# Four mixing-and-expert layers on one core: six blocks and two sides of 32 graphs, or one block and three sides of 16, 24 and 24

## The chip, the cores and the metric

The kernel runs on one core of a Trainium2 chip, in one launch. The metric is the device time of one execution in microseconds (us). Five engines matter: PE (TensorE, matmuls), DVE (VectorE), ACT (ScalarE), POOL (GpSimd) and SP (SyncE, which here only issues DMAs). PE's clock has two levels, 1.2 and 2.4 GHz; the profile gives the mean that was granted as a share of the higher one (0.97 is nearly always 2.4 GHz, 0.5 is always 1.2 GHz).

## The reference

64 graphs of 128 nodes with 128 features pass through four layers. A layer mixes within each graph (an attention whose mask is the graph's adjacency matrix), then sends each node (a token; there are 8192) to its best experts of eight, each a two-layer network, and adds the weighted result to the input. Cut to what matters:

```
for k in 0..3:
    h = mixing_k(layernorm(x), adj)         # per graph: scores 128x128, mask, softmax, times values
    xf = layernorm(h)                       # 8192 x 128
    logits = xf @ Wg + bg                   # 8 experts; layers 0, 2, 3 take the best two, layer 1 the best one
    y = sum over chosen e of  w_e * ( act(xf @ W1[e] + b1[e]) @ W2[e] + b2[e] )
    x = x + y                               # layer 1: non-finite values replaced, 1280 tokens per expert at most
```

The hidden width is 512 in layers 0 to 2 and 256 in layer 3; the activation is Gelu in layers 0 and 3 and Relu in 1 and 2. Layer 0's mixing has two more linear maps and three normalisations, layer 3's has four scores, chosen by four kinds of edges. Nothing of a layer can be mixed for a graph until both expert results of all its 128 tokens are there.

## The kernel before, in words

The 64 graphs are eight *halves* of 8 graphs; a half is two *blocks* (`u`) of 4 graphs, and a block is 128 partitions by 512 columns, four 128x128 squares. The program is six blocks in a row: `setup`, `mix0` to `mix3` (a layer each), `finish`. Each ends in a barrier of all engines (`Sems.end`).

Within a layer `run_slots` (L135) goes through ten *slots*. In slot s half s is in stage F (load, residual, normalisation, projections), half s-1 in stage B (scores, softmax), half s-2 in stage C (values, output, routing). So the mixing takes ten slots for eight halves. Into this order `Woven` puts the experts' instructions at planned times, in slots.

Routing (`route_rows_dve`, `route_pool`): each token gets a row number within its expert's list, and POOL writes the token (128 features, its weight, its destination: 130 floats) with an indirect DMA into `routed_rows` in memory, 128 tokens at a time (L523, 448 of them). A plan (`plan_pe`, `plan_dve`, from L741) then turns the eight counts into a table of *tiles* of 128 rows, one expert each.

The experts (`Experts`, from L834) take the tiles of one *side* of 32 graphs: 72 tiles (40 in layer 1). Side 0 is run "ahead", in slots 6.25 to 10 of its own layer; side 1 "behind", in slots 0 to 4 of the next layer (`AHEAD`, `BEHIND`, L1033; numbers are tiles per slot). Side 1 of layer 3 is left for `finish`: 72 tiles with no mixing beside them. Four tiles are a *quad*:

```
q loads:  s.dma_start(X.row[q % 4][:, i, :], R.xbuf[self.side][bass.ds(r[i], P), :])   # SP, 4 x 65 KB
L885      pe.transpose(X.xy[...], X.row[...])             # 4 per quad
L895      pe.matmul(X.hid[...], X.w[...], X.xT[...])      # 4 per tile (2 in layer 3)
L907      pe.matmul(y, X.hT[...], R.wall[...])            # 4 per tile (2 in layer 3)
L909      pe.matmul(y, R.ones_b[0:3, :], R.ball[...])     # the bias b2, 3 rows in bf16, 1 per tile
L973      v.tensor_tensor(y, g4(X.xy[q % 2]), wide(row[:, :, P]), ALU.mult)   # times the token's weight
L1000     g.indirect_dma_start(R.ybuf[...], ...)          # POOL: 4 scatters per quad, 64 KB each
```

The scatter puts each result at its token's place, twice per token. In the next layer SP loads both results of a block with one DMA (`load_y`, L567, 512 KB), POOL adds them (L1318), and DVE adds the sum to the input (`residual_dve`). POOL also turns the adjacency into masks (L1545; L1678 for layer 3's kinds), and DVE puts -1e30 where an edge is missing.

## Time and profile before

| | before |
|---|---|
| median of the runs, us (3 runs) | 2404.79 (2400.05 to 2405.34) |
| profiled execution, us | 2400.93 |
| its span, us | 2399.0 |
| mean granted PE clock | 0.836 |
| PE, DVE, ACT, POOL busy, us | 1719.0, 1297.5, 1160.6, 1242.2 |

The span is the time from the first to the last recorded instruction of the profiled execution; 1.9 us of that execution lie outside it. Busy times are sums over each engine's instructions, and a busy PE at the lower clock takes twice as long for the same matmul.

### The profile page before, as it was taken

Reading aid. Unit: us, or ns where it says so; the run is one execution under the profiler, and the core shown is the slowest. Engines: PE = TensorE matmul, PEld = TensorE weight load, DVE = VectorE, ACT = ScalarE, POOL = GpSimd, SP = SyncE. Lnnn points to the kernel's source line nnn. Section 1 sums busy time; section 2 is a strip of 40 time slices with the busy share of each in tenths; the row PEclk is TensorE's granted clock in tenths of the full one; section 3 lists DMA queues with packets and bytes.
Section 4 is the critical chain, followed back from the end, with each engine's and each line's share of the span. In section 5 each row is a group of like instructions: output and inputs, shape, how many; then the busy total and the mean of one; then the engine's idle time right before and its main releaser. Section 6 shows DMA issues by size and latency. Waiting matters only on the chain. (4 is left out here: it accounts for less than half of the span.)

```text
span 2399.0 us, 42892 instructions
## 1 busy us (share of the span) xinstructions
PE 1719.0 (72%) x12013; PEld 1506.1 (63%) x12013; DVE 1297.5 (54%) x5154; ACT 1160.6 (48%) x3446; POOL 1242.2 (52%) x1156
## 2 busy tenths in 40 slices
PE   1566579895688866785688359991999836884692
PEld 1455468784677754675677258881988735773582
DVE  3798966552344428653576576451456567652242
ACT  0454466563365544553466246650667644652241
POOL 2043525456343444335456556665556775677365
PEclk9776679897898986898899569995999966887696
DMA  4112211121421215211322432223222152232355
GB/s 121 45 45 71 66 38 58 54 71 48 140 82 53 64 53 185 72 58 45 117 88 65 150 88 68 81 70 107 77 87 74 61 180 63 80 87 66 88 156 189
DMA packets 185935, 204.51 MB, mean 85 GB/s; under 512 B 40268, under 2 KB 131309, under 8 KB 185706
## 3 DMA queue, kind: packets, MB, share of 16 engines
q1 hardware_dynamic: 143466, 121.52, 17.7%
q0 software_dynamic: 30720, 59.27, 7.3%
q10 hardware_dynamic: 11520, 20.98, 2.4%
q8 instruction: 105, 1.72, 0.3%
q14 instruction: 124, 1.02, 0.1%
...
## 5 line engine op out<-in xcount | busy, mean ns | idle before, releaser
L1000 POOL DMA_INDIRECT expert_rows<-sb_x_y,sb_x_dest x512 | 511.9, 1000 | 669.2 <-DVE sb_x_y L973 534.0
L940 ACT ACTIVATE sb_x_hT<-hid,sb_wall 128x128 f32<-128x128 f32 x1760 | 511.4, 374 | 567.6 <-PE hid L895 558.0
L523 POOL DMA_INDIRECT routed_rows<-sb_send,sb_slot x448 | 445.6, 995 | 284.0 <-DVE sb_send L506 152.4
L895 PE MATMUL hid<-sb_x_xT,sb_x_w 128*128 128x128 f32 x3520 | 545.7, 297 | 27.5 <-DVE sb_x_w L965 20.9
L907 PE MATMUL xy<-sb_wall,sb_x_hT 128*128 x3520 | 501.7, 284 | 27.5 <-ACT sb_x_hT L940 18.3
L965 DVE COPY sb_x_w<-sb_wall 128x512 f32 (+1 forms) x512 | 235.7, 467 | 506.9 <-PE hid L895 450.5
L895 PEld LDWEIGHTS hid<-sb_x_xT,sb_x_w 128*128 128x128 f32 x3520 | 461.5, 202 | 60.8 <-issue 27.7
L907 PEld LDWEIGHTS xy<-sb_wall,sb_x_hT 128*128 128x128 f32 x3520 | 453.0, 199 | 34.6 <-issue 34.0
L646 PE MATMUL ps<-sb_const,sb_xn 128*128 128x128 f32 x384 | 69.3, 330 | 196.3 <-DVE sb_xn L239 174.7
L646 PEld LDWEIGHTS ps<-sb_const,sb_xn 128*128 128x128 f32 x384 | 51.8, 167 | 206.2 <-issue 106.3
L934 ACT ACTIVATE sb_x_xT<-xy 128x512 f32<-128x512 f32 x128 | 78.5, 613 | 210.8 <-PE xy L885 210.2
L885 PE MATMUL xy<-sb_const,sb_x_row 128*128 128x128 f32 x512 | 85.3, 294 | 129.3 <-DMA sb_x_row<-routed_rows 129.3
L885 PEld LDWEIGHTS xy<-sb_const,sb_x_row 128*128 128x128 f32 x512 | 66.4, 153 | 130.5 <-issue 130.5
L909 PE MATMUL xy<-sb_ball,sb_ones_b 3*128 x512 | 116.3, 227 | 0.0
L705 ACT ACTIVATE sb_pr<-sb_sc,sb_softmax 128x128 f32<-128x128 f32 x256 | 98.9, 393 | 18.3 <-DVE sb_softmax L695 18.2
L683 ACT ACTIVATE sb_tT<-ps 128x512 f32<-128x512 f32 x160 | 91.3, 607 | 31.0 <-PE ps L646 20.0
L972 DVE CAST sb_x_dest<-sb_x_row 128x4 int32<-128x4 f32 x128 | 25.7, 201 | 132.9 <-PE xy L909 73.9
L1318 POOL TENSOR_TENSOR sb_yin<-sb_yin 128x512 f32<-128x512 f32 x48 | 60.9, 1287 | 68.2 <-DMA sb_yin<-expert_rows 68.0
L211 DVE BATCH_NORM_STATS2 sb_stats<-sb_xw 128x6 f32<-128x128 f32 x448 | 95.9, 280 | 0.3
L635 PE MATMUL ps<-sb_const,sb_pr 128*128 128x128 f32 x256 | 55.8, 364 | 54.2 <-ACT sb_pr L705 38.2
L973 DVE TENSOR_TENSOR sb_x_y<-xy,sb_x_row 128x512 f32<-128x512 f32 x128 | 87.3, 682 | 0.0
L909 PEld LDWEIGHTS xy<-sb_ball,sb_ones_b 3*128 3x128 bf16 x512 | 46.6, 91 | 64.3 <-issue 5.6
...
## 6 DMA issues: line engine op xcount, KB each, us to landing
sb_x_row<-routed_rows SPq DMA_DIRECT2D x512, 65.0 KB
sb_yin<-expert_rows SPq DMA_DIRECT2D x48, 512.0 KB, 6.1
...
expert_rows<-sb_x_y,sb_x_dest POOLq DMA_INDIRECT x512
routed_rows<-sb_send,sb_slot POOLq DMA_INDIRECT x448, 2.3
```

What stands on the lines that cost most here:

```text
L211: last = v.bn_stats(st[:, j, :], tile)
L523: g.indirect_dma_start(R.xbuf[T.side], bass.IndirectOffsetOnAxis(ap=R.slot[:, c, u * GB + j:u * GB + j + 1], axis=0), R.send[u][:, c, j, : ...
L646: last = pe.transpose(R.ps[u][:, g * P:(g + 1) * P], src[u][:, g * P:(g + 1) * P], R.ident)
L683: a.activation(dst[u], R.ps[u], func, bias=bias, scale=scale, alpha=alpha).then_inc(S[out], 1)
L705: last = a.activation(R.pr[u][:, g * P:(g + 1) * P], R.sc[u][:, g * P:(g + 1) * P], ACT.Exp, bias=R.nmx[:, c:c + 1], accum_out=R.sm[:, c:c ...
L885: last = pe.transpose(X.xy[(q + 1) % 2][:, i * P:(i + 1) * P], X.row[q % 4][:, i, 0:P], R.ident)
L895: last = pe.matmul(X.hid[n % 2][:, cs], X.w[n % 3][:, cs], X.xT[q % 2][:, t:t + P], start=True, stop=True)
L907: pe.matmul(y, X.hT[n % 2][:, c * P:(c + 1) * P], R.wall[:, bass.ds(e * self.WB + (self.H + c * P), P)], start=(c == 0), stop=False)
L909: last = pe.matmul(y, R.ones_b[0:3, :], R.ball[0:3, bass.ds(e * P, P)], start=False, stop=True)
L940: last = a.activation(X.hT[n % 2][:, cs], X.hid[n % 2][:, cs], func, bias=R.wall[:, bass.ds(e * self.WB + (self.WC + c), 1)])
L965: v.tensor_copy(X.w[n % 3][:, 0:self.H], R.wall[:, bass.ds(e * self.WB, self.H)]).then_inc(S[sem + "w"], 1)
L1000: g.indirect_dma_start(R.ybuf[k % 2][self.side][0:SIDE_TOKENS * TOPK[k], :], bass.IndirectOffsetOnAxis(ap=X.dest[q % 2][:, i:i + 1], axis= ...
```

## The change

The six blocks become one. The generators of all halves of all layers, five times eight (the fifth "layer" only adds the last results and stores the output), are put in one order by planned time, `Woven.run`; half n of layer k begins at slot 8k+n, so that the layers follow each other at eight slots instead of ten. There is no barrier between them.

The sides are three, of two, three and three halves (`SIDE`). Each side of each layer has a window of slots for its tiles (`WINDOWS`, in slots after the layer's start): 40, 56 and 56 tiles (24, 32 and 32 in layer 1), 544 in all where there were 512. A side's tiles start about a slot after its last half was routed. The experts' weights of the next layer are loaded at slot 12.45 of a layer, after its last window.

Results are no longer scattered. DVE adds b2 to each result tile (544 additions of 128x128; the bias matmul is gone), SP stores a quad with one DMA of 256 KB where it stands, and in the next layer POOL gathers the rows of a half's tokens with indirect DMAs (`gather_pool`, L486: 16 per half, 8 where one expert is taken), half a slot ahead of the half. DVE multiplies by the token's weight and adds (`residual_dve`, 256 operations of 128x128). The routed rows lose weight and destination (128 floats). The plan also makes a table of the gathered rows' places (`slot_y`).

Besides: the mask of layers 0 to 2 is added on PE (a bf16 matmul, `hide`), layer 3's kinds are made on DVE, the normalisation has 13 small operations instead of 18, layer 0's last scale with the addition of its input, and the repair of layer 1's results, stand on POOL.

On PE the order shows the end of layer 0. Before, the last of side 0's tiles (L907, L909) is followed by the block's end (a branch), the next block's preparation of layer 1's weights (L2032 to L2038) and only then the first rows of side 1 (L885):

```order
L909 MATMUL xy<-sb_ball,sb_ones_b 128x128
L1105 UNCONDITIONAL_BRANCH
L1371 UNCONDITIONAL_BRANCH
L2032 MATMUL ps<-sb_const,sb_wq 128x128
L2035 MATMUL ps<-sb_wk,sb_pr 128x128
L2036 MATMUL ps<-sb_wv,sb_pr 128x128
L2037 MATMUL ps<-sb_cols,sb_wk 128x1
L2038 MATMUL ps<-sb_cols,sb_wv 128x1
L885 MATMUL xy<-sb_const,sb_x_row 128x128 x4
```

Now layer 0's tile matmuls (L868 down, L856 up) stand on both sides of the transposes of layer 1's normalised graphs (L599):

```order
L868 MATMUL xy<-sb_wall,sb_x_hT 128x128
L599 MATMUL ps<-sb_const,sb_xn 128x128 x8
L856 MATMUL hid<-sb_x_xT,sb_x_w 128x128 x4
L868 ISA
L868 MATMUL xy<-sb_wall,sb_x_hT 128x128
```

No branch stands between the layers any more, and the mixing of one layer is woven into tiles of the one before.

On POOL, before, within layer 2 (`mix2`): scatters (L1000), the tests for non-finite results of layer 1 (L1486, L1487) and routes (L523):

```order
L1000 DMA expert_rows<-sb_x_y,sb_x_dest 8192x128 x8
L1486 TENSOR_SCALAR sb_yin<-sb_yin 128x512
L1487 TENSOR_SCALAR sb_yin<-sb_yin 128x512
L1486 TENSOR_SCALAR sb_yin<-sb_yin 128x512
L1487 TENSOR_SCALAR sb_yin<-sb_yin 128x512
L523 DMA routed_rows<-sb_send,sb_slot 33920x130 x16
L1000 DMA expert_rows<-sb_x_y,sb_x_dest 8192x128 x20
L523 DMA routed_rows<-sb_send,sb_slot 33920x130 x16
L1000 DMA expert_rows<-sb_x_y,sb_x_dest 8192x128 x16
```

Now, from the last half of layer 2 into layer 3: a mask (L544), gathers (L486), the weighting and repair of layer 1's results (L1323 to L1328), routes (L469):

```order
L544 TENSOR_SCALAR sb_mask<-sb_adj 128x512 x2
L486 DMA sb_yin<-expert_rows,sb_slot_y 128x128 x8
L1323 TENSOR_TENSOR sb_yin<-sb_yin,sb_wts 128x512 x2
L1327 TENSOR_SCALAR sb_yin<-sb_yin 128x512
L1328 TENSOR_SCALAR sb_yin<-sb_yin 128x512
L1327 TENSOR_SCALAR sb_yin<-sb_yin 128x512
L1328 TENSOR_SCALAR sb_yin<-sb_yin 128x512
L469 DMA routed_rows<-sb_send,sb_slot 26624x128 x16
L486 DMA sb_yin<-expert_rows,sb_slot_y 128x128 x16
```

The scatters between the routes are gone, and gathers stand in their place, a fixed number per half: 8 for top-1 results and 16 for top-2 ones.

The diff, cut:

```diff
+GT = 2 * HG
+LAYERS = 4
+HALVES = GRAPHS // HG
...
-TILES = [-(-(SIDE_TOKENS * k // P + E - 1) // IDS) * IDS for k in TOPK]
...
+SIDE = [0, 0, 1, 1, 1, 2, 2, 2]
...
+TILES = [[-(-(n * k // P + E - 1) // IDS) * IDS for n in SIDE_TOKENS] for k in TOPK]
...
+WINDOWS = [[(4.35, 6.9), (7.35, 9.4), (10.35, 12.4)]] + [[(4.85, 6.9), (7.35, 9.4), (10.35, 12.4)]] * 2 + [[(4.85, 6.9), (7.35, 9.2), (10.3, 12.2)]]
...
+FINISH = [(31.65, 32.0), (32.1, 32.9), (33.3, 33.6), (33.95, 34.25), (34.3, 34.6), (36.3, 36.6), (36.65, 36.95), (37.0, 37.3)]
...
+def route_pool(g, S, T, R):
+
     g.wait_ge(S["routed"], T.half)
     for u in T.us:
-        for c in range(TOPK[k]):
+        g.wait_ge(*either(S, T, "send_ready", u))
+        for c in range(TOPK[T.k]):
             for j in range(GB):
-                g.indirect_dma_start(R.xbuf[T.side], bass.IndirectOffsetOnAxis(ap=R.slot[:, c, u * GB + j:u * GB + j + 1], axis=0),
-                                     R.send[u][:, c, j, :], None).then_inc(S[f"sent{u}"], 16)
-
-
...
+def gather_pool(g, S, T, R):
...
+    k = T.k - 1
+    R.tiles.stored(g, S, k, T.side)
+    g.wait_ge(S["placed"], k * SIDES + T.side + 1)
+    for u in T.us:
+        if T.old:
+            g.wait_ge(S["y_used"], T.block[u] - U)
+        y = R.yin[u][:, 0:GB * TOPK[k] * P].rearrange("p (g c d) -> p g c d", g=GB, c=TOPK[k])
+        for j in range(GB):
+            for c in range(TOPK[k]):
+                n = T.n * HG + (u - T.us[0]) * GB + j
+                g.indirect_dma_start(y[:, j, c, :], None, R.ybuf[k % 2][T.side][0:TILES[k][T.side] * P, :],
+                                     bass.IndirectOffsetOnAxis(ap=R.slot_y[:, c, n:n + 1], axis=0)).then_inc(S[f"y{u}"], 16)
...
+def residual_dve(v, S, T, R):
+
+    k = T.k - 1
...
-        n = TOPK[k - 1]
         v.wait_ge(S[f"x{u}"], T.loaded)
-        if T.it:
-            v.wait_ge(S[f"stored{u}"], T.loaded - 16)
-        v.wait_ge(S["finite" if n == 1 else "y_sum"], T.block[u])
-        y = R.yin[u][:, 0:GB * n * P].rearrange("p (g k d) -> p g k d", g=GB, k=n)
-        v.tensor_tensor(g4(R.xw[u]), g4(R.xin[u]), y[:, :, 0, :], ALU.add).then_inc(S["y_used"], 1)
...
+    if TOPK[k] == 1:
+        for u in T.us:
+            chain.wait(R.finite_at[u])
+            v.tensor_tensor(R.xw[u], R.xin[u], R.yin[u][:, 0:BC], ALU.add).then_inc(S["y_used"], 1)
+    else:
+        first = {}
+        for c in range(2):
+            for u in T.us:
+                y = R.yin[u].rearrange("p (g c d) -> p g c d", g=GB, c=2)
+                if c == 0:
+                    gathered(v, S, T, u)
+                else:
+                    chain.wait(first[u])
+                if k == 3:
+                    last = v.tensor_tensor(g4(R.xw[u]), g4((R.xin, R.xw)[c][u]), y[:, :, c, :], ALU.add)
+                else:
+                    for g in range(GB):
+                        n = T.n * HG + (u - T.us[0]) * GB + g
+                        cs = slice(g * P, (g + 1) * P)
+                        last = v.scalar_tensor_tensor(R.xw[u][:, cs], y[:, g, c, :], R.w[:, c, n:n + 1], (R.xin, R.xw)[c][u][:, cs],
+                                                      ALU.mult, ALU.add)
+                if c == 0:
+                    first[u] = chain.done(last)
+                else:
+                    last.then_inc(S["y_used"], 1)
     v.wait_ge(S["y_used"], T.last)
...
-            for c in range(self.NC):
-                pe.matmul(y, X.hT[n % 2][:, c * P:(c + 1) * P], R.wall[:, bass.ds(e * self.WB + (self.H + c * P), P)],
-                          start=(c == 0), stop=False)
-            last = pe.matmul(y, R.ones_b[0:3, :], R.ball[0:3, bass.ds(e * P, P)], start=False, stop=True)
+            for c in range(Y.NC):
+                last = pe.matmul(y, X.hT[n % 2][:, c * P:(c + 1) * P], R.wall[:, bass.ds(e * Y.WB + (Y.H + c * P), P)],
+                                 start=(c == 0), stop=(c == Y.NC - 1))
             if n % QUAD == QUAD - 1:
-                last.then_inc(S[sem + "y_ps"], 1)
...
-        def result(q):
-            row, dest, y = X.row[q % 4], X.dest[q % 2], X.y[q % 2]
-            v.wait_ge(S[sem + "y_ps"], q + 1)
+                v.wait_ge(S["h_ps"], n - 2)
+            v.tensor_copy(X.w[n % 3][:, 0:Y.H], R.wall[:, bass.ds(e * Y.WB, Y.H)]).then_inc(S["w"], 1)
+
+        def result(Y, q, e):
+            v.wait_ge(S["y_ps"], q + 1)
             if q >= 2:
-                v.wait_ge(S[f"{sem}out{q % 2}"], 16 * QUAD * (q // 2))
-            v.tensor_copy(dest, row[:, :, P + 1])
-            v.tensor_tensor(y, g4(X.xy[q % 2]), wide(row[:, :, P]), ALU.mult).then_inc(S[sem + "y"], 1)
...
-    def run_pool(self, g, S):
-        R, X, sem, Q, k = self.R, self.R.X, self.sem, self.quads, self.k
-
-        def scatter(q):
-            g.wait_ge(S[sem + "y"], q + 1)
+                self.y_stored(v, S, q - 2)
             for i in range(QUAD):
-                g.indirect_dma_start(R.ybuf[k % 2][self.side][0:SIDE_TOKENS * TOPK[k], :],
-                                     bass.IndirectOffsetOnAxis(ap=X.dest[q % 2][:, i:i + 1], axis=0), X.y[q % 2][:, i, :], None,
-                                     bounds_check=SIDE_TOKENS * TOPK[k] - 1, oob_is_err=False).then_inc(S[f"{sem}out{q % 2}"], 16)
...
+        def load(Y, q):
+            r = self.rows_of(s, Y, q)
             if q >= 4:
-                s.wait_ge(S[sem + "y"], q - 3)
+                s.wait_ge(S["rT_ps"], q - 3)
             for i in range(QUAD):
-                s.dma_start(X.row[q % 4][:, i, :], R.xbuf[self.side][bass.ds(r[i], P), :]).then_inc(S[f"{sem}rows{q % 4}"], 16)
...
-BEHIND = {1: [20, 18, 18, 16], 2: [11, 10, 10, 9], 3: [20, 18, 18, 16], 4: [72]}
-AHEAD = {0: [16, 16, 20, 20], 1: [8, 10, 11, 11], 2: [16, 16, 20, 20], 3: [16, 16, 20, 20]}
...
+        def store(Y, q):
+            s.wait_ge(S["y"], q + 1)
+            to = R.ybuf[Y.k % 2][Y.side][(q - Y.q0) * QUAD * P:(q - Y.q0 + 1) * QUAD * P, :]
+            s.dma_start(to.rearrange("(i p) d -> p i d", p=P), X.y[q % 2]).then_inc(S[f"yst{q % 4}"], 16)
...
+        for Y in self.streams:
+            yield Y.start - 0.1
+            s.wait_ge(S["table"], Y.no)
...
-def y_sum_pool(g, S, T, R):
-
-    for u in T.us:
-        y = R.yin[u][:, 0:2 * BC].rearrange("p (g k d) -> p g k d", g=GB, k=2)
-        g.wait_ge(S[f"y{u}"], T.loaded)
-        g.tensor_tensor(y[:, :, 0, :], y[:, :, 0, :], y[:, :, 1, :], ALU.add).then_inc(S["y_sum"], 1)
...
+    def pool(self, g):
+        S, T, R = self.S, self.T, self.R
+        yield T.h - 0.65
+        self.masks(g)
+        yield T.h - 0.5
+        gather_pool(g, S, T, R)
+        yield T.h - 0.2
+        self.cleaned(g)
+        yield T.h + 2.82
+        route_pool(g, S, T, R)
...
-        R.xbuf = [nc.dram_tensor(f"routed_rows{side}", (XROWS, ROW), F32, kind="Internal").ap() for side in range(2)]
-        R.ybuf = [[nc.dram_tensor(f"expert_rows{n}{side}", (TOKENS, P), F32, kind="Internal").ap() for side in range(2)] for n in range(2)]
+        R.xbuf = [nc.dram_tensor(f"routed_rows{side}", (XROWS, P), F32, kind="Internal").ap() for side in range(SIDES)]
+        R.ybuf = [[nc.dram_tensor(f"expert_rows{n}{side}", (TMAX * P, P), F32, kind="Internal").ap() for side in range(SIDES)] for n in range(2)]
...
-        steps = [lambda: setup(nc, R, D), lambda: mix0(nc, R), lambda: mix1(nc, R), lambda: mix2(nc, R), lambda: mix3(nc, R),
-                 lambda: finish(nc, R)]
-        for step in steps[:phases]:
-            step()
...
+        halves = [MIXES[h // HALVES](R, S, Half(h)) for h in range((LAYERS + 1) * HALVES)]
...
+        with nc.Block() as block:
+            @block.sync
+            def _(s):
+                Woven(W.sync(s, S), *[m.sync(s) for m in halves], *[plan_sync(s, S, R, T) for T in lasts], R.tiles.run_sync(s, S)).run()
+
+            @block.gpsimd
+            def _(g):
+                Woven(W.start_pool(g, S), *[m.pool(g) for m in halves]).run()
+
+            @block.tensor
+            def _(pe):
+                Woven(W.start_pe(pe, S), *[m.pe(pe) for m in halves], R.tiles.run_pe(pe, S)).run()
```

## Rows read from the trace of the kernel before

**Rows 1.** The page: busy time, share of the span and instructions of each engine.
```profile
PE 1719.0 (72%) x12013; PEld 1506.1 (63%) x12013; DVE 1297.5 (54%) x5154; ACT 1160.6 (48%) x3446; POOL 1242.2 (52%) x1156
```

**Rows 2.** Six stretches: length; PE, PEld, DVE, ACT, POOL busy; PEclk; DMA; GB/s.
```profile
38.00:280.00 242.00, 149.27 (x784) 117.87 (x785) 199.93 (x963) 116.17 (x302) 89.15 (x74) 0.76 0.22 69
670.00:890.00 220.00, 186.44 (x1311) 163.02 (x1310) 97.03 (x358) 127.75 (x377) 88.15 (x84) 0.91 0.20 61
1115.00:1150.00 35.00, 1.19 (x4) 0.92 (x4) 3.25 (x10) 0.00 (x0) 13.93 (x14) 0.55 0.25 78
1420.00:1620.00 200.00, 186.64 (x1476) 169.79 (x1477) 106.65 (x422) 120.30 (x399) 119.06 (x118) 0.97 0.25 71
1660.00:1890.00 230.00, 199.83 (x1592) 183.48 (x1593) 127.86 (x423) 139.75 (x440) 137.16 (x117) 0.94 0.30 93
2350.00:2399.00 49.00, 4.73 (x33) 3.79 (x32) 10.10 (x14) 2.10 (x7) 23.78 (x21) 0.58 0.52 189
```

**Rows 3.** Row maxima of the mixing, one per half: first and last start, by stretch.
```profile
L695 DVE TENSOR_SCALAR sb_softmax<-sb_softmax x5: 171/172/173, 61.5 to 227.6; 128x8 f32<-128x8 f32 x5
...
L695 DVE TENSOR_SCALAR sb_softmax<-sb_softmax x2: 170/170/171, 1373.3 to 1410.6; 128x8 f32<-128x8 f32 x2
...
L695 DVE TENSOR_SCALAR sb_softmax<-sb_softmax x3: 170/171/193, 1410.6 to 1521.8; 128x8 f32<-128x8 f32 x3
...
L695 DVE TENSOR_SCALAR sb_softmax<-sb_softmax x4: 170/170/171, 676.4 to 885.2; 128x8 f32<-128x8 f32 x4
...
L695 DVE TENSOR_SCALAR sb_softmax<-sb_softmax x4: 170/171/177, 1737.0 to 1909.8; 128x8 f32<-128x8 f32 x4
```

**Rows 4.** PE in order of time: start, length, instructions; tiles of layers 2 and 3.
```profile
1500.43 0.60 PE L885 MATMUL xy<-sb_const,sb_x_row 128*128 128x128 f32 x4
1500.87 1.06 PE L907 MATMUL xy<-sb_wall,sb_x_hT 128*128 x8
...
1505.62 1.06 PE L895 MATMUL hid<-sb_x_xT,sb_x_w 128*128 128x128 f32 x8
...
1507.50 0.23 PE L909 MATMUL xy<-sb_ball,sb_ones_b 3*128 x1
1507.66 0.20 PE L347 MATMUL ps<-sb_chosen,sb_tri_b 128*128 128x64 bf16 x1
...
2310.65 0.71 PE L895 MATMUL hid<-sb_x_xT,sb_x_w 128*128 128x128 f32 x4
...
2311.90 0.71 PE L895 MATMUL hid<-sb_x_xT,sb_x_w 128*128 128x128 f32 x4
```

**Rows 5.** PE from the tile plan of layer 2 to the first rows of its experts.
```profile
1393.72 0.17 PE L750 MATMUL hid<-sb_before_b,sb_ones_b 128*128 128x8 bf16 x1
...
1424.83 0.45 PE L885 MATMUL xy<-sb_const,sb_x_row 128*128 128x128 f32 x1 [6.28 <-DMA sb_x_row<-routed_rows]
```

**Rows 6.** In order of time, the start: first layer weight issued, first normalisation.
```profile
25.91 0.35 SPq L1955 DMA_DIRECT2D sb_wq<-L_wqT  x1
...
44.63 1.64 DVE L211 BATCH_NORM_STATS2 sb_stats_ahead<-sb_xin 128x6 f32<-128x128 f32 x8
```

**Rows 7.** The two indirect DMAs of POOL: duration ns min/median/max, landing, idle before.
```profile
L1000 POOL DMA_INDIRECT expert_rows<-sb_x_y,sb_x_dest x512: 964/972/1492, 346.5 to 2365.1; - x171
...
  issue: 134.9, 443
...
L523 POOL DMA_INDIRECT routed_rows<-sb_send,sb_slot x448: 954/958/1973, 149.0 to 2212.5; - x150
...
DMA to landing us min/median/max: 2.3/2.3/4.5
```

**Rows 8.** Groups by line: busy us, mean ns, idle before.
```profile
L973 DVE TENSOR_TENSOR sb_x_y<-xy,sb_x_row 128x512 f32<-128x512 f32 x128 | 87.3, 682 | 0.0
...
L1678 POOL TENSOR_SCALAR sb_v<-sb_adj 128x512 uint8<-128x512 int32 x48 | 74.0, 1567 | 2.2 <-DMA sb_adj<-adj 2.0
```

**Rows 9.** The page, DMA issues: KB each, us to landing.
```profile
sb_yin<-expert_rows SPq DMA_DIRECT2D x48, 512.0 KB, 6.1
```

More of the change, by code:

```diff
@@ L255, in each, with ln_apply_act @@
-def each(start, end, *chains):
-    chains, part = list(chains), start
-    while chains:
-        for chain in list(chains):
-            if next(chain, chain) is chain:
-                chains.remove(chain)
-        part = min(end, part + (end - start) / 18)
-        yield part
-def late(steps, work):
-    for _ in range(steps):
-        yield
-    work()
-def ln_apply_act(a, S, T, out, x, shifted, count, ready, B):
-    if T is None:
-        return
-    a.wait_ge(S[shifted], count)
+def ln_apply_act(a, S, T, out, x, shifted, ready, B):
+    a.wait_ge(S[shifted], T.half)
@@ L293, in graphs_of @@
 def graphs_of(T, tiles):
[L294 removed]
+    return [tiles[u][:, g * P:(g + 1) * P] for u in T.us for g in range(GB)]
 class Views:
@@ L753, in plan_sync @@
-def plan_sync(s, S, R, side):
-    yield plan_time(side, 0) + 0.5
-    s.wait_ge(S["pad_table"], side + 1)
-    r = R.nc.values_load_multi_w_load_instructions(
-        R.tab_pad[side], engines=[s.engine], min_val=0, max_val=XROWS - P,
-        skip_runtime_bounds_check_because="a side has no more rows than an expert's part of the buffer holds")[1]
-    for e in range(E):
-        s.dma_start(R.xbuf[side][bass.ds(r[e], P), :], R.pad).then_inc(S["padded"], 16)
-    s.wait_ge(S["padded"], 16 * E * (side + 1))
-    for u in range(U):
-        s.wait_ge(S[f"sent{u}"], 16 * GB * TOPK[R.layer] * (TURNS // 2) * (side + 1))
@@ new lines, in plan_dve, with plan_sync @@
+    yield T.h + 2.96
+    chain.wait(at)
+    for c in range(TOPK[k]):
+        last = v.tensor_tensor(R.slot_y[:, c, n0:n1], R.slot[:, c, n0:n1], R.away[:, c, n0:n1], ALU.add)
+    last.then_inc(S["placed"], 1)
+def plan_sync(s, S, R, T):
+    yield T.h + 2.9
+    no = T.k * SIDES + T.side + 1
+    s.wait_ge(S["pad_table"], no)
+    r = R.nc.values_load_multi_w_load_instructions(
+        R.tab_pad[T.side], engines=[s.engine], min_val=0, max_val=XROWS - P,
+        skip_runtime_bounds_check_because="a side has no more rows than an expert's part of the buffer holds")[1]
+    for e in range(E):
+        s.dma_start(R.xbuf[T.side][bass.ds(r[e], P), :], R.pad).then_inc(S["padded"], 16)
@@ L1020, in run_sync @@
-        if after is not None:
-            after.idle(s, S)
-        for q in range(Q):
-            if q >= 4:
-                yield self.due(QUAD * (q - 3)) + 0.001
-            r = R.nc.values_load_multi_w_load_instructions(
-                R.tab_r[self.side][0:1, q * QUAD:(q + 1) * QUAD], engines=[s.engine], min_val=0, max_val=XROWS - P,
-                skip_runtime_bounds_check_because="a tile's first row lies in an expert's part of the buffer or in the idle rows")[1]
-            load(q, r)
```

2411 lines of the change are left out of this document (1076 added, 1335 removed).

## The prediction

> **What bounds the kernel now.** I read the page's shares first: PE is busy 72% of the span, the other engines half of it [rows 1]. A share over unlike stages says little, so the second view is the table of stretches [rows 2]. Where tiles stand beside mixing, PE is busy 85 to 93% at a clock of 0.91 to 0.97: these stretches are bound by PE. Elsewhere it is not: layer 0's slots without tiles run at 0.76, 35 us between two layers have 1.19 us of PE work at 0.55, and the last 49 us have 4.73. So PE is the scarce engine, but only where there are tiles.
>
> The work that PE must do follows from its rows in order of time [rows 4]: a full-clock tile of layer 2 takes 1507.66 - 1505.62 = 2.04 us, its bias 0.16 of that, and the transposes of a quad 0.44, or 0.11 per tile: 2.15 in all. A tile of layer 3 takes 1.25 + 0.11 = 1.36. Before, there are 368 tiles of the first kind and 144 of the second: 987 us. After, the tile without bias is 2.0 (1.2 in layer 3, where the two missing products leave the bias the same 0.16), and there are 392 and 152: 966. The change hardly lessens PE's work; what it can win is the sparse time.
>
> The third view is the row maxima of the mixing, one per half, whose spacing is the length of a slot [rows 3]: 41.5 us in layer 0 without tiles, 37.3 in layer 2 without, 55.6 with tiles in layer 2, 69.6 in layer 1 beside layer 0's (Gelu) tiles, 57.6 in layer 3.
>
> **The change part by part.** I count the new program in slots and sum it by stretch.
>
> Mixing work of PE per slot: layer 0 has 149.27 us busy at 0.76 in some 5.5 slots, 20.6 each. For the others I take off the tiles: 186.64 x 0.97 - 72 x 2.15 = 26 us in 3.6 slots of layer 2, and 199.83 x 0.94 - 70 x 2.15 = 37 in 4 slots of layer 3 [rows 2]; I take 9 per slot. The same stretches tell how much longer than PE's full-clock work a stretch with tiles is: 200 us for 181 of work is 1.10 for layer 2's own; 230 for 188 is 1.22 for layer 2's tiles beside layer 3; 220 for 170 is 1.30 for layer 0's beside layer 1. I use 1.30 for layer 0, 1.15 (between 1.10 and 1.22) for layers 1 and 2, 1.2 for layer 3.
>
> Windows, by the table in the diff:
> Layer 0: 6.65 slots, 3.2 of them in layer 0 and 3.45 in layer 1: 152 x 2.0 + 3.2 x 20.6 + 3.45 x 9 = 401, x 1.30 = 521.
> Layer 1: 6.15 slots, 88 x 2.0 + 55 = 231, x 1.15 = 266.
> Layer 2: 152 x 2.0 + 55 = 359, x 1.15 = 413.
> Layer 3, first two: 96 x 1.2 + 3.2 x 9 = 144, x 1.2 = 173; the last 56 tiles have nothing beside them, 67 x 1.08 = 73.
> Together 1446.
>
> Between windows lie 6.0 slots without tiles (0.45, 0.95 and 0.45 in each layer), at 38 us, near the 37.3 of layer 2's row: 228. Before the first window lie 4.1 slots after the first row maximum. That maximum stood at 61.5; the first layer's weights were issued only at 25.91 [rows 6], behind the setup that is now woven in, so I put it at 36.5; 4.1 x 38 = 156 makes 192 for the start.
>
> Handover: a side's tiles wait for its last half's routing. From the plan's matmul to the first rows on PE layer 2 took 1424.83 - 1393.72 = 31 us, the last 6.28 of them waiting for the rows [rows 5]. The last side of layer 3 has nothing to hide this: 1.1 slots, 38. For the other eleven sides most windows begin some 0.85 slots after the plan's matmul, 32 to 36 us where no tiles stand. That just covers the 31, with the mixing of the next halves as what PE does meanwhile, so I cost them at nothing; that the cover fails is rival (B).
>
> POOL: 512 scatters of 972 ns and 448 routes of 958 [rows 7] become 448 gathers and the same routes. The engine pauses 134.9 / 443 = 0.30 us before each, so one costs 1.28. A gather is nowhere in the trace; the nearest rows are these two, the longest of them 1.97. I take 1.28 with the pause. A half with top-2 results on both sides then has 32 x 1.28 = 41 us of POOL, as long as a slot without tiles; in layers 2 and 3 that stretches the sparse slots by a few us: +15 in all. The gathers cannot be below 0.95 + 0.3; at 1.97 + 0.3 = 2.27 they would be the longer engine in most slots, 32 x 1.8 = 57 against 38 to 60: up to +150.
>
> The end: the last three halves need the last side, so 48 gathers stand behind its last tile: 4 for the last result and store, 48 x 1.28 = 61, and 7 for landing (2.3 [rows 7]), addition and output: 72. Before, this was some 49 us [rows 2].
>
> The row shows an indirect DMA at 0.96 to 0.97 in the median, with 1.49 and 1.97 at most, amid DVE copies. The Trainium skill ("DMA: Bandwidth & Descriptors", section "SWDGE vs HWDGE vs iDMA") says that the rings of POOL's DMAs are SBUF state which GpSimd writes, and from which DVE locks it out in its two-port mode. Nearly all of the 960 here were not held up, so the trace shows little of it; if each gather of the end took the longest scatter's 1.49, that would add 48 x 0.52 = 25 us.
>
> A landing takes 2.3 us, but the next DMA is issued 1.28 after the last [rows 7], so they overlap. The same page ("Anatomy of one DMA") fits 2.0 us plus bytes over 436e3 to one such DMA, an estimate of 2.15 for 64 KB, and its "Rules for kernel authors" call a DMA of under 64 KB mostly overhead. Were the gathers one after the other at that, the end would have 103 us in place of 61, and the sum 42 more; the overlap in the row speaks for 61.
>
> DVE: 544 additions of 128x128 come, 128 weightings of 128x512 at 682 ns go [rows 8]. A quarter of 682 is 170; with a fixed cost per instruction I take 250 (bounds 170 and 400): +136 - 87. The 256 weighted additions cost as much again each, +64; layer 3's kinds come from POOL, where they took 74 us [rows 8]. DVE goes from 1297 to some 1450 of 2000 us, and in the stretches with tiles, where it is 44 to 55% busy [rows 2], to 65%: off the path, so nothing. The load of both results, 512 KB in 6.1 us [rows 9], goes; it was issued ahead, so nothing.
>
> The sum: 192 + 1446 + 228 + 38 + 72 + 15 = 1991 of span. The profiled execution was 1.9 above its span, and the median 3.9 above that execution: 1997, and I say **2000 us**.
>
> Bounds: with all factors at 1.0 (PE never waits, clock always full) the windows take 401 + 231 + 359 + 144 + 67 = 1202 and the time is 1997 - 244 = 1753; with 1.3 everywhere they take 1563 and it is 2114, with the dear gathers 2264.
>
> **The rivals.**
> (A) Slower than before: the gather is much dearer than the scatter, as it reads 128 scattered rows from memory. The place is POOL's row of routes and gathers, which is fixed per half. A slot of POOL is then 13.33 gathers plus 22 us (routes, masks, sums) in the 24 middle slots. With 192 and 4 slots of 65 ahead, and about 330 behind plus 88 more gathers, 2400 is passed at 3.3 us per gather; at 4 us the 24 slots take 75 each, 1810, and the whole about 2600. Against it, the longest of 960 indirect DMAs took 1.97; for it, all of those write to memory, and none reads. Chance 0.04.
> (B) The handovers fail: POOL is in order, so the routes of a side's last half stand behind gathers; 31 us and 20.5 for 16 routes are 52, against some 35 of cover. Eleven windows start some 17 us late, and what follows waits too: 1997 + 187 = about 2185. For it: POOL has 41 us per slot. Against: in slots stretched by tiles there is room. Chance 0.25.
> (C) The packing is better: the gaps fill because an engine runs ahead of its planned place, and the factors go to 1.05 (1262, 184 less): with 60 of the 228 filled, 1997 - 184 - 60 = about 1755. For it: PE waits little in the best stretch [rows 2]; against: no such stretch holds Gelu tiles. Chance 0.08.
> (D) The layers do not overlap as the plan says: half 0 of the next layer needs side 0 only, but the gathers of half 2 need side 1, whose last tile stands 0.6 slots before; if each layer waits one slot there, 3 x 42 = 125: 2125. Chance 0.05.
>
> **How the numbers follow.** My forecast has 0.58, with its own range of 1850 to 2110 (factors of 1.08 to 1.25, and gathers up to 1.8). With (B) and (D) above and the upper part of (C) below, the range that should hold 8 in 10 is 1830 to 2200. About 0.2% (5 us) is what a measurement of this kernel can tell from no change: faster 0.95, within it 0.01, slower 0.04, for only (A) leads to 2400 or beyond.
>
> **What would show it.** Right: no stretch with PE almost idle between the layers; row maxima at 37 to 45 us without tiles and 50 to 70 with; a mean clock of 0.9 or more; gathers at about 1 us on POOL; 65 to 75 us from the last tile to the end. Wrong: gathers of 2 us and more, or POOL busy over 80%; PE waiting at each window's first rows for over 10 us (B); the row maxima of a layer's third half waiting for gathers (D); tile stretches at factors under 1.08 (C). A fall of the clock inside the windows would make the factors wrong upwards.

## The result and the profile after

The changed kernel takes 2161.39 us in the median (2156.93 to 2165.65, 4 runs) against 2402.72 for the one before, a ratio of 0.8995 with a 95% interval of 0.8971 to 0.902: 241 us less. I had forecast 2000 us, some 400 less. The direction holds, and so does the wide range of 1830 to 2200; but 2161 lies outside the range of the forecast itself, 1850 to 2110, and the size is off by 161 us. The experiments are about those.

The page's first part, of the changed kernel:

```profile
PE 1589.7 (74%) x12105; PEld 1464.6 (68%) x12129; DVE 1276.8 (59%) x5212; ACT 1169.9 (54%) x3524; POOL 1118.7 (52%) x1044
```

The span is 2162.0 us and the mean clock 0.869. PE's share has hardly moved from [rows 1], because both its work and the span fell.

The table of stretches (length; PE, PEld, DVE, ACT, POOL busy; PEclk; DMA share; GB/s), in order: layer 0's first and second window, the time between its second and third, layer 2's second window, the time behind it, its third window, then the last handover, the last 56 tiles and the end:

```profile
200.00:376.00 176.00, 140.99 (x1019) 129.31 (x1020) 102.89 (x454) 104.78 (x299) 64.99 (x59) 0.87 0.19 61
411.00:565.00 154.00, 137.29 (x1156) 129.64 (x1156) 98.47 (x408) 106.93 (x327) 85.41 (x76) 1.00 0.29 88
565.00:620.00 55.00, 22.99 (x133) 18.37 (x133) 26.78 (x127) 16.68 (x42) 38.88 (x36) 0.67 0.26 79
...
1343.00:1489.00 146.00, 136.86 (x1175) 132.84 (x1176) 81.43 (x325) 96.92 (x321) 59.74 (x60) 0.98 0.33 101
1489.00:1544.00 55.00, 22.27 (x147) 20.56 (x148) 35.47 (x148) 18.24 (x51) 38.08 (x37) 0.71 0.27 83
1544.00:1692.00 148.00, 138.63 (x1211) 135.95 (x1211) 92.33 (x359) 103.34 (x334) 61.18 (x60) 0.98 0.34 102
1937.00:1993.00 56.00, 1.22 (x22) 0.94 (x22) 12.64 (x48) 0.00 (x0) 35.28 (x36) 0.54 0.28 88
1993.00:2086.00 93.00, 68.01 (x499) 62.33 (x500) 32.50 (x116) 41.90 (x126) 26.75 (x28) 0.83 0.38 112
2086.00:2162.00 76.00, 0.99 (x7) 0.62 (x5) 8.65 (x16) 0.32 (x2) 46.65 (x48) 0.52 0.28 86
```

In [rows 2] there was a stretch of 35 us between layers in which PE was busy for 1.19 us, at a clock of 0.55. Now the emptiest stretches inside stand elsewhere, between a layer's second and third window; there PE is busy for 22 us in 55, at 0.67 to 0.71: better filled, but 20 us longer. Layer 2's windows are as full as the fullest of before.

The first rows of the tiles on PE and the additions of b2 on DVE, from the page (busy, mean ns of one, idle before it and what ended that), and POOL's two indirect DMAs from the view by line (duration ns min/median/max, first and last start):

```profile
L846 PE MATMUL xy<-sb_const,sb_x_row 128*128 128x128 f32 x544 | 92.1, 297 | 149.8 <-DMA sb_x_row<-routed_rows 149.7
...
L935 DVE TENSOR_TENSOR sb_x_y<-xy,sb_b 128x128 f32<-128x128 f32 x544 | 120.6, 283 | 98.6 <-PE xy L868 97.5
```

```profile
L486 POOL DMA_INDIRECT sb_yin<-expert_rows,sb_slot_y x448: 940/952/3352, 430.6 to 2151.6; - x150
...
L469 POOL DMA_INDIRECT routed_rows<-sb_send,sb_slot x448: 954/967/3637, 122.2 to 1986.7; - x150
```

A gather takes 952 ns, as long as the scatters and routes of [rows 7] (972 and 958). An addition of b2 takes 283 ns, in the bounds I gave. But PE waits 149.7 us for sides' first rows, 52.6 of it for the last side of all, where the sum had 38 us for that and nothing for the others.

Term by term, with the windows' ends read from the last activation of their tiles:

| | sum | measured |
|---|---|---|
| start, to the first tiles | 192 | 199.5 |
| layer 0's three windows | 521 | 493 |
| layer 1's | 266 | 312 |
| layer 2's | 413 | 411 |
| layer 3's first two | 173 | 200 |
| the last 56 tiles | 73 | 93 |
| ten stretches between windows | 228 + 15 | 322 |
| last handover | 38 | 57 |
| the end | 72 | 76 |

The profiled span is 2162.0 us, 171 over the sum's 1991.

### The profile page after: what moved, and what is told of

Its sections match the earlier page's. It is cut to its first block and busy times, and to the rows that moved or that the text cites. A ratio compares the mean times of both kernels' runs of the same rounds, so it can differ in the third digit from the quotient of the medians.

```text
span 2162.0 us, 43161 instructions
## 1 busy us (share of the span) xinstructions
PE 1589.7 (74%) x12105; PEld 1464.6 (68%) x12129; DVE 1276.8 (59%) x5212; ACT 1169.9 (54%) x3524; POOL 1118.7 (52%) x1044
## 5 line engine op out<-in xcount | busy, mean ns | idle before, releaser
L902 ACT ACTIVATE sb_x_hT<-hid,sb_wall 128x128 f32<-128x128 f32 x1872 | 543.7, 377 | 468.2 <-PE hid L856 464.4
L469 POOL DMA_INDIRECT routed_rows<-sb_send,sb_slot x448 | 468.0, 1045 | 406.6 <-DVE sb_slot L458 268.2
L486 POOL DMA_INDIRECT sb_yin<-expert_rows,sb_slot_y x448 | 448.8, 1002 | 334.1 <-DMA expert_rows<-sb_x_y 200.3
L868 PE MATMUL xy<-sb_wall,sb_x_hT 128*128 x3744 | 535.2, 284 | 56.1 <-ACT sb_x_hT L902 36.5
L856 PE MATMUL hid<-sb_x_xT,sb_x_w 128*128 128x128 f32 x3744 | 538.2, 286 | 38.5 <-DVE sb_x_w L928 28.2
L868 PEld LDWEIGHTS xy<-sb_wall,sb_x_hT 128*128 128x128 f32 x3744 | 474.7, 196 | 77.9 <-issue 76.2
L856 PEld LDWEIGHTS hid<-sb_x_xT,sb_x_w 128*128 128x128 f32 x3744 | 487.8, 201 | 49.2 <-ACT sb_x_xT L895 31.5
L846 PE MATMUL xy<-sb_const,sb_x_row 128*128 128x128 f32 x544 | 92.1, 297 | 149.8 <-DMA sb_x_row<-routed_rows 149.7
L935 DVE TENSOR_TENSOR sb_x_y<-xy,sb_b 128x128 f32<-128x128 f32 x544 | 120.6, 283 | 98.6 <-PE xy L868 97.5
L599 PE MATMUL ps<-sb_const,sb_xn 128*128 128x128 f32 x384 | 66.7, 322 | 81.6 <-DVE sb_xn L234 60.0
L599 PEld LDWEIGHTS ps<-sb_const,sb_xn 128*128 128x128 f32 x384 | 52.5, 165 | 89.4 <-DVE sb_xn L234 60.8
L544 POOL TENSOR_SCALAR sb_mask<-sb_adj 128x512 bf16<-128x512 int32 x48 | 73.2, 1540 | 60.8 <-DMA sb_adj<-adj 60.5
L570 DVE TENSOR_TENSOR sb_xw<-sb_xin,sb_yin 128x512 f32<-128x512 f32 x16 | 10.9, 695 | 120.6 <-DMA sb_yin<-expert_rows,sb_slot_y 120.1
L652 ACT ACTIVATE sb_pr<-sb_sc,sb_softmax 128x128 f32<-128x128 f32 x192 | 74.3, 398 | 7.4 <-DVE sb_softmax L644 7.3
L286 PEld LDWEIGHTS ps<-sb_gate,sb_tT 128*128 128x128 f32 x512 | 64.8, 205 | 10.8 <-ACT sb_tT L327 10.8
```

The lines of the kernel that those rows point to most:

```text
L469: g.indirect_dma_start(R.xbuf[T.side], bass.IndirectOffsetOnAxis(ap=R.slot[:, c, n:n + 1], axis=0), R.send[u][:, j, :], None).then_inc(S[f ...
L486: g.indirect_dma_start(y[:, j, c, :], None, R.ybuf[k % 2][T.side][0:TILES[k][T.side] * P, :], bass.IndirectOffsetOnAxis(ap=R.slot_y[:, c, ...
L599: last = pe.transpose(R.ps[u][:, g * P:(g + 1) * P], src[u][:, g * P:(g + 1) * P], R.ident)
L846: last = pe.transpose(X.xy[(q + 1) % 2][:, i * P:(i + 1) * P], X.row[q % 4][:, i, :], R.ident)
L856: last = pe.matmul(X.hid[n % 2][:, cs], X.w[n % 3][:, cs], X.xT[q % 2][:, t:t + P], start=True, stop=True)
L868: last = pe.matmul(y, X.hT[n % 2][:, c * P:(c + 1) * P], R.wall[:, bass.ds(e * Y.WB + (Y.H + c * P), P)], start=(c == 0), stop=(c == Y.NC ...
```

## The experiments

Every ratio is to the kernel before, which was run again beside the experiments and took 2397 to 2401 us in the median. Runs of one kernel lie up to 15 us apart (those of the kernel before up to 25), so a difference of 10 us between two kernels is not told from nothing.

**One part taken back at a time.** First the layers apart: the planned times of layer k are put off by 2k slots (the diffs here and below are cut).

```diff
+def shifted(steps, k):
+    for t in steps:
+        yield t + GAP * min(k, LAYERS - 1)      # GAP = 2
-self.start, self.end = (HALVES * k + at for at in WINDOWS[k][side])
+self.start, self.end = ((HALVES + GAP) * k + at for at in WINDOWS[k][side])
```

Expected: 

> One part undone: the layers stand ten slots apart in the order, not eight, so a layer's mixing is through before the next one's begins; the windows of tiles keep their places after the layer's start, and all else stays (one block, three sides, gathers, no bias matmul). The wait of a layer's last half on the next layer's first half is left out, since that half now comes later. Theory 1, the overlap of the layers is where most of the gain comes from: six more slots of 38 to 45 us, less some 40 us of waits at handovers that the empty slots now cover: +180 to +240 over the changed kernel, 2340 to 2400 us. Rival, the gain lies in the sides, the gathers and the lighter tile: under +80, since engines run ahead of an order with holes in it.

Measured: 2233.93 us, ratio to before 0.9319 (0.9293 to 0.9345), 73 us over the changed kernel. My theory asked for 180 at the least; it falls, and the rival's bound of 80 holds. The stretches show where the rest went (the time behind layer 0's second window, the time from its third window to layer 1's first tiles, and the third window itself):

```profile
551.00:585.00 34.00, 3.50 (x33) 3.38 (x33) 18.79 (x82) 0.25 (x1) 23.29 (x22) 0.55 0.27 85
738.00:822.00 84.00, 59.77 (x306) 44.68 (x306) 57.32 (x259) 42.01 (x100) 58.10 (x53) 0.76 0.54 164
585.00:738.00 153.00, 141.50 (x1120) 133.14 (x1118) 66.53 (x243) 99.81 (x311) 52.24 (x49) 0.96 0.29 84
```

With the layers apart, each of three layers has a stretch of 84 to 89 us without tiles where the overlapped kernel has 20 to 26: 185 us more in all. Against it the stretches ahead of the third windows are 20 us shorter each (34 us here against 55), and the second and third windows of layers 0 to 2, which held the next layer's mixing, are shorter by 53 in all (this one has 153 us against 162). Overlap fills the sparse time, but what fills it is taken into windows in which PE is already full.

Then two sides as well:

```diff
-SIDE = [0, 0, 1, 1, 1, 2, 2, 2]
+SIDE = [0, 0, 0, 0, 1, 1, 1, 1]
+WINDOWS = [[(6.35, 9.4), (10.35, 13.4)]] * 3 + [[(6.35, 9.4), (10.3, 12.9)]]
```

Expected: 

> Two parts undone: layers ten slots apart, and two sides of 32 graphs (72 tiles each, 40 in layer 1) with windows 6.35 to 9.4 and 10.35 to 13.4, last side alone at the end. One block, stores and gathers, and the tile without bias stay. Theory 1: three sides are worth little by themselves; they are what makes an overlap of the layers possible. Then it is 20 to 60 us over the run with layers apart and three sides, from 16 more tiles and 16 more gathers at the end. Rival, the three sides carry the gain: 100 us or more over it.

Measured: 2338.33 us, 0.9746 (0.972 to 0.9773), 104 over the run before it: the rival's side of the line, by little. Taken back in this order, the third side is worth more than the overlap. The handover behind side 0, the stretch between layers 0 and 1, and the end:

```profile
505.00:558.00 53.00, 1.59 (x26) 1.49 (x26) 20.14 (x82) 0.31 (x2) 35.54 (x36) 0.53 0.24 70
...
776.00:889.00 113.00, 67.59 (x344) 52.33 (x344) 71.41 (x317) 47.25 (x119) 85.04 (x80) 0.70 0.44 131
...
2244.00:2338.00 94.00, 0.72 (x4) 0.53 (x4) 11.49 (x20) 0.00 (x0) 60.87 (x64) 0.52 0.31 91
```

Most of it lies where tiles cannot start yet. The first tiles start at 294.0 us instead of 201.2, and the three stretches between layers take 113, 146 and 136 us instead of 84 to 89, which is 231 us more; the end adds 20. The windows, and the handovers inside the layers, give back 145.

The bias matmul back in the changed kernel, with zeros:

```diff
-                                 start=(c == 0), stop=(c == Y.NC - 1))
+                                 start=(c == 0), stop=False)
+            last = pe.matmul(y, R.ones_b[0:3, :], R.zero3, start=False, stop=True)
```

Expected: 

> One suspected gain given back: each result tile gets a fifth matmul of the bias's shape (3 rows of ones by 3 rows of zeros, bf16), which adds nothing to the result; the addition of b2 on DVE stays. 544 times 0.16 us is 87 us of PE. Theory 1, in the windows PE sets the pace (it is busy 0.80 to 0.94 of them): +50 to +85. Rival, windows are paced by the mixing's chain and by handovers, and PE has room: under +20.

Measured: 2262.94 us, 0.9442 (0.9405 to 0.9479): 101 us more, above my bound of 85. That is 0.186 us for each of 544, where the matmul itself is 0.16 [rows 4]: a microsecond of PE costs 1.16 in the mean. All of it lies in the windows, which are 102 us longer in all, while the stretches between them, the start and the end are no longer than before. Layer 2's second window, to be held against 1343 to 1489 above, grew by 15 us at the same clock (146 to 161):

```profile
1397.00:1558.00 161.00, 154.04 (x1231) 140.76 (x1231) 81.20 (x325) 98.33 (x323) 60.88 (x61) 0.98 0.31 92
```

Both together, two sides apart and the bias-shaped matmul, close the account.

```diff
 # the run with two sides, and in it
+            last = pe.matmul(y, R.ones_b[0:3, :], R.zero3, start=False, stop=True)
```

Expected: 

> Two sides, layers ten slots apart, and the bias-shaped matmul (of zeros) in each of 512 tiles: the work split as in the kernel before, in one block with stores and gathers. It closes the account. Theory: the parts add, so 2338 plus 512 x 0.186 (the 101 us that 544 such matmuls cost in the changed kernel) = about 2433, some 35 above before, because the 64 gathers behind the last tile take 80 us where before the end took 45. Rival, the bias costs less where windows are not full: 2338 + 50 = 2390, and one block with gathers is worth as much as six with scatters.

Measured: 2440.39 us, 1.0163 (1.0121 to 1.0206), slower than before, as the theory had it (2433). So along this way the 241 us are made up of +39 (one block, stores and gathers, the moved small operations), -102 (bias matmul), -104 (three sides) and -73 (overlap). The +39 is what is left over, and no run takes it apart. Taken in another order the parts could differ; the bias matmul cost about the same in both places.

**Gathers doubled.** Each gather has a second one beside it, of 32-byte rows that nobody reads. (Before a half's gathers POOL also waits until the second ones of earlier halves have landed.)

```diff
+                g.indirect_dma_start(R.twice[...], None, R.ybuf[...].rearrange("r (a b) -> (r a) b", b=8),
+                                     bass.IndirectOffsetOnAxis(ap=R.slot_y[:, c, n:n + 1], axis=0)).then_inc(S["twice"], 16)
```

Expected: 

> One suspected cost doubled: before each gather POOL issues a second one of the same 128 places, whose rows of 8 floats go to a buffer that nobody reads; 448 more indirect DMAs, some 570 us of POOL in all. Theory 1, POOL's queue is on the path at the handovers and the end: 61 us at the end (48 x 1.28), 20 us at each of the handovers where gathers stand ahead of a last half's routes, and slots of 32 + 16 indirect DMAs (61 us) in the stretches without tiles: +200 to +350. Rival, POOL has room everywhere but at the end (it is busy 52%): +60 to +100.

Measured: 2451.19 us, 1.0223 (1.0193 to 1.0253): 290 more, within the theory's bounds. The last handover and the end:

```profile
2102.00:2179.00 77.00, 1.34 (x23) 1.10 (x23) 12.64 (x48) 0.00 (x0) 54.87 (x57) 0.53 0.24 68
2313.00:2448.00 135.00, 0.59 (x4) 0.40 (x4) 8.64 (x16) 0.00 (x0) 91.84 (x96) 0.51 0.19 50
```

POOL is busy 63% of that span and still costs 0.65 us for each DMA added. If a gather of twice the price acts like two gathers, it would have made the whole change slower than before.

**The handovers.** POOL, DVE and ACT of the changed kernel behind layer 2's second window, in order of time (start, length, instructions, idle before and its releaser):

```profile
1494.94 1.13 POOL L486 DMA_INDIRECT sb_yin<-expert_rows,sb_slot_y  x1 [28.87 <-DMA expert_rows<-sb_x_y]
...
1504.46 0.15 DVE L458 CAST sb_slot<-sb_r 128x8 int32<-128x8 f32 x1
...
1506.47 1.65 ACT L250 ACTIVATE sb_send<-sb_xw,sb_ln 128x128 f32<-128x128 f32 x4 [4.44 <-DVE sb_ln L226]
...
1514.33 0.95 POOL L486 DMA_INDIRECT sb_yin<-expert_rows,sb_slot_y  x1 [0.30 <-issue]
...
1515.58 1.01 POOL L469 DMA_INDIRECT routed_rows<-sb_send,sb_slot  x1 [0.30 <-issue]
```

The third half of the next layer is the first that needs side 1. Its gathers stand ahead of the last half's routes on POOL, wait 28.87 us for side 1's last store, and then take 20; the routes' row numbers were there at 1504.46 and the tokens to be written at 1508.1, 7 us ahead of the first route, and side 2's tiles wait for the routes. At the very end the same order holds on DVE too:

```profile
1953.48 0.69 DVE L570 TENSOR_TENSOR sb_xw<-sb_xin,sb_yin 128x512 f32<-128x512 f32 x1 [11.96 <-DMA sb_yin<-expert_rows,sb_slot_y]
...
1966.46 0.17 DVE L458 CAST sb_slot<-sb_r 128x8 int32<-128x8 f32 x1
...
1966.90 1.00 POOL L469 DMA_INDIRECT routed_rows<-sb_send,sb_slot  x1 [5.01 <-DVE sb_slot L458]
```

DVE's additions of last results (L570) wait for gathers, and the row numbers of the last routes stand behind them. The first run changes that place alone. FINISH has two slots for each half, that of its gathers on POOL and that of its additions on DVE; shown are the third to the fifth half:

```diff
-FINISH = [..., (33.3, 33.6), (33.95, 34.25), (34.3, 34.6), ...]
+FINISH = [..., (33.86, 34.7), (33.95, 35.2), (34.75, 35.6), ...]
```

Expected: 

> The order of the last handover alone: in the list FINISH the gathers of the third half's last results (and the DVE additions that wait for them) stand behind the routes of layer 3's last half instead of ahead of them; the three additions then stand among the last 56 tiles. Theory 2, what is left over my sum lies at the handovers, because POOL and DVE take their work in order and a gather that waits for a side's last store stands ahead of the routes that the next side waits for: the last half's ranks were counted at 1940.5 and its routes issued from 1966.9, so some 25 us go, and the wait of 52.6 us before the last tiles shrinks to about 28: -20 to -35 from 2161. Rival, the end is paced by the number of gathers and tiles: within 8 us of 2161.

Measured: 2127.18 us, 0.8863 (0.8808 to 0.8917), 34 less than the changed kernel, at the theory's upper end; the fastest of all kernels here. Its last handover and last tiles, the starts there on POOL and on PE, and what DVE's additions wait for among the last tiles, in the changed kernel and in this one (us, times, longest):

```profile
1947.00:1980.00 33.00, 1.33 (x23) 1.08 (x23) 10.90 (x47) 0.04 (x1) 20.54 (x21) 0.58 0.33 104
1980.00:2057.00 77.00, 68.76 (x500) 62.78 (x500) 34.85 (x117) 41.96 (x126) 42.09 (x44) 0.92 0.53 155
```

```profile
1953.36 0.97 POOL L469 DMA_INDIRECT routed_rows<-sb_send,sb_slot  x1 [8.13 <-DVE sb_slot L458]
...
1980.00 1.09 PE L846 MATMUL xy<-sb_const,sb_x_row 128*128 128x128 f32 x4 [28.90 <-DMA sb_x_row<-routed_rows]
```

```profile
DVE sb_xw L570 <- DMA sb_yin<-expert_rows,sb_slot_y: 38.9, 3, 27.1
...
DVE sb_xw L570 <- DMA sb_yin<-expert_rows,sb_slot_y: 4.3, 1, 4.3
```

The wait is 28.90 where it was 52.6, and the 56 tiles take 77 us where they took 93, since DVE's additions, which in the changed kernel had waited 38.9 us for gathers among these tiles, now stand where the gathers have come; PE's waits there for the weights' copies on DVE fell from 22.0 us to 3.6. From the end of the next-to-last window the program takes 185 us instead of 225, 40 less. In the profiles this window ends at 1947 instead of 1937, though the order up to there is the same: such differences ahead of the changed place are the spread of single runs.

The second run does the like at the other three places:

```diff
-        yield T.h - 0.5
+        yield T.h - (0.15 if T.n == 2 else 0.5)        # the gathers; the residual from 0.03 to 0.28
-WINDOWS: (10.35, 12.4)
+WINDOWS: (10.02, 12.4)                                 # layers 0 to 2, last side
```

Expected: 

> The order of the other three handovers of a last side (layers 0 to 2): the gathers of the next layer's third half stand behind the routes of the last half, the window of the last side begins at slot 10.02 instead of 10.35, and the third half's residual on DVE stands at 0.28 of its slot instead of 0.03. Theory 2: POOL idled 18 to 29 us there with the routes standing behind; the routes come 11 to 25 us earlier and PE waits less at three windows (25.9, 14.7 and 18.1 us now): -25 to -50 from 2161. Rival, PE's work is what counts and what is moved forward there is missing later: within 12 us of 2161.

Measured: 2179.95 us, 0.9086 (0.9035 to 0.9137): 19 us over the changed kernel. The theory asked for a gain, and the rival's 12 us are passed too. The waits for rows did fall, from 25.9, 14.7 and 18.1 us to 13.3, 7.4 and 8.7, and the three stretches by 40 in all; but the windows behind them grew by 54. Layer 1's third window (104 us before) and layer 2's (148), and what PE and DVE wait for in the first:

```profile
1056.00:1195.00 139.00, 100.12 (x768) 93.77 (x768) 85.74 (x333) 69.94 (x234) 87.43 (x76) 0.86 0.28 86
...
1552.00:1713.00 161.00, 146.79 (x1227) 143.61 (x1227) 103.71 (x416) 104.60 (x337) 78.03 (x76) 0.94 0.35 104
```

```profile
1073.77 2.05 PE L856 MATMUL hid<-sb_x_xT,sb_x_w 128*128 128x128 f32 x8 [16.28 <-DVE sb_x_w L928]
```

```profile
1061.56 0.69 DVE L1337 TENSOR_TENSOR sb_yin<-sb_yin 128x512 uint8<-128x512 f32 x1 [16.65 <-POOL sb_yin L1324]
```

The three places differ. In layer 0 the stretch is 16 us shorter and the window 7 longer: 9 us gained. In layer 2 it is even: 12.6 us less ahead of the window, 12.6 more in it. In layer 1 the window lost 35, and the edit itself is the cause of a part: the repair of layer 1's results stands on POOL only in its weighting and tests, and DVE's part of it (L1337, in the function `finite`) kept its place at slot -0.05, while the gathers and POOL's weighting (L1324), on which it waits, went behind the routes. So DVE stood still for 16.65 us ahead of the copies of the tiles' weights, and PE waited 16.28 us for those. Where the rest of the 35 comes from is not shown. The theory of 25 to 50 us at these places falls. That what is moved forward is missing later, the rival, fits layer 2 alone; a run in which the repair moves along was not made.

Both orders together:

```diff
+FINISH as in the first run; gathers, residual and windows as in the second
```

Expected: 

> Both orders together. Theory 2: the two gains lie in different stretches and add: -45 to -85 from 2161, so 2075 to 2115. Rival: under 20 us.

Measured: 2131.81 us, 0.8893 (0.8843 to 0.8942): within the spread of the first run alone, and not the sum of two gains. Nor is it the sum of 34 less and 19 more: the order of the end gains 48 us upon the second run, and the second run's moves cost 5 upon the first. Layer 0 gains 8 us here too, and layer 1 loses 18. So the moves inside cost something between nothing and 20 us as they stand, while the end gains the same again (186 us instead of 225).

**Other sides.** 24, 24 and 16 graphs in every layer, with the windows and the end's order to match:

```diff
-SIDE = [0, 0, 1, 1, 1, 2, 2, 2]
+SIDE = [0, 0, 0, 1, 1, 1, 2, 2]
```

Expected: 

> Sides of 24, 24 and 16 graphs instead of 16, 24 and 24, with windows a slot later for the first side (5.35 to 7.5, 8.02 to 10.2, 10.4 to 12.7; layer 3 8.02 to 10.0 and 10.3 to 11.7), the gathers that wait for a side's last store behind the last routes of the next, and the last results' places to match. Theory: the end loses 16 tiles that run alone (16 x 1.66 = 27 us) and 16 gathers behind them (20), and the tiles of the second side fill part of the last handover's 53 us: -60 to -110 from 2161. Rival: the first tiles come a slot later (45 us at the start), and what the end gains the start gives back: within 20 us of 2161 or above.

Measured: 2153.13 us, 0.898 (0.8929 to 0.9031), 8 less than the changed kernel, which the intervals do not tell from nothing: the rival. From the end of the next-to-last window it needs 142 us instead of 225, but its first tiles start at 248.1 instead of 199.5, 49 us of the 83, and most of the rest goes on the way to that window.

The same sides in layer 3 alone, upon the best version:

```diff
+SIDE = [[0, 0, 1, 1, 1, 2, 2, 2]] * 3 + [[0, 0, 0, 1, 1, 1, 2, 2]]
```

Expected: 

> The end of the best version so far (third half's last results behind the last routes, 2127) with the sides of layer 3 alone changed to 24, 24 and 16 graphs (windows 5.35 to 7.4, 8.35 to 10.0, 10.3 to 11.7): 40 tiles run alone instead of 56, and 32 gathers stand behind the last tile instead of 48. Theory: 16 x 1.38 = 22 and 16 x 1.28 = 20 go, a part of that comes back because layer 3's first tiles stand half a slot later: -20 to -40 from 2127. Rival, the tiles that no longer run alone only fill up layer 3's earlier windows: within 10 us of 2127.

Measured: 2143.77 us, 0.8924 (0.8887 to 0.8962), 17 over 2127, though the intervals overlap: neither theory. In its profile the stretch ahead of layer 3's first tiles is 54.5 us instead of 21.2. The last 40 tiles took 91 us, as long as the changed kernel's last 56 (93), and the end behind them, with 32 gathers, 55 instead of 75:

```profile
1998.00:2089.00 91.00, 56.57 (x356) 52.70 (x356) 28.92 (x89) 29.86 (x90) 57.30 (x60) 0.76 0.45 130
```

```profile
PE hid L857 <- DVE sb_x_w L929: 31.3, 4, 8.8
```

```profile
DVE sb_xw L571 <- DMA sb_yin<-expert_rows,sb_slot_y: 26.8, 4, 8.9
```

PE waited four times, 31.3 us in all, for the weights' copies on DVE, and DVE four times for gathers, with its additions of last results (the views of either engine's waits in that stretch: us, times, longest). Whether a better place for these additions would bring back what the last tiles lost is open.

## Why the prediction was right in direction and wrong in size

*The bound.* Right: PE paces the stretches with tiles; the bias run shows it, with all of its 102 us in the windows, at 1.16 us per microsecond of PE work.

*The gain from the sparse time.* Half right. I said that the change hardly lessens PE's work, counting 32 added tiles against the bias, and that it can win only the sparse time. The account gives the bias matmul -102, as much as the three sides, and the overlap of the layers -73.

*Mixing work per slot, 9 us.* Wrong, and the first mis-sized term. I read it from the last 3.6 slots of layer 2 and the first 4 of layer 3 [rows 2], in some of which, by the kernel before's ten slots for eight halves, one or two of the three stages are empty. If the stages weigh the same, these hold 2.6 and 3 full slots, and the same rows give 10 and 12 us by this estimate. Now nearly every slot with tiles is full, since one layer's end meets the next one's start. With PE's busy time times clock, less the tiles, the windows hold 13 us per slot in layer 1, 11 in layer 2 and 12 in layer 3 (by the sum's 3.2 slots; its two windows have 3.9, which makes 9.5). At those layers' own pace (312 us for 255 of work, 200 for 152) that is 30 and 11 of the 73 us by which layers 1 and 3 were longer than my terms. The other 32 are the pace: 1.22 and 1.31, where I had 1.15 and 1.2. In layer 2 a better pace, 1.10 and not 1.15, hid the missing work, and in layer 0 the pace was 1.23 and not 1.30, 28 us to the good.

*Eleven handovers at nothing.* Wrong, the largest part: the stretches between windows measured 322 against 243. Rival (B) named the place, routes behind gathers on POOL, and gave it 187 us; PE's waits for rows inside are 97, and over 10 us at six of the twelve windows, the sign that I had set for (B). How much of the 79 us is the waits, and how much is mixing that PE must do somewhere, stays open. The swapped order shortened the waits and did not shorten the program, but one of its three places was spoiled by a step that kept its place, one gained 9 us, and one was even.

*The last handover, 38 us.* Wrong by 19. I took layer 2's 31 us as the measure, though in the kernel before PE had waited longer for the rows of this same side, the last one:

```profile
2240.89 1.09 PE L885 MATMUL xy<-sb_const,sb_x_row 128*128 128x128 f32 x4 [45.35 <-DMA sb_x_row<-routed_rows]
```

What the sum left out is that in the new order POOL's gathers and DVE's additions of last results stand ahead of the last routes; with these behind the routes the handover is 33 us.

*The last tiles, 73 us.* Wrong by 20: DVE's additions stood ahead of the tiles' weights. With these moved, 77 remain. I had put DVE off the path, at 1450 us; it was busy for only 1277, and yet its order held PE up.

*Gathers at 1.28 us, 48 of them behind the last tile, 72 us.* Right: 952 ns and the pause, 76 us. The 48 of the end ran within 61 us, one after the other on POOL and overlapped in their landing, of which the last took 2.46 us. The Trainium skill ("DMA: Bandwidth & Descriptors", "Anatomy of one DMA") fits 2.0 us plus bytes over 436e3 to one DMA, an estimate of 2.15 for 64 KB. That is near this one landing; each of the 48 added 1.27 us to the time.

*The rivals.* (A) seems to have had its threshold too high: I put the turn at 3.3 us per gather, and with two DMAs of 1.25 in place of one the kernel was already 54 us slower than before. (C) did not happen. (D) named the right place, the third half's gathers, but the stretch there became 44 to 55 us where I had 36, and not a slot longer. It is the weight given to (B) and (D) that made the wide range reach 2161. Of my signs of being right, the mean clock of 0.9 did not come: it was 0.869.
